# Attention results kept transposed, their sums inverted as a 32-column tile

### What does this kernel compute?

```python
def _L0_xattn_ref(x, cross_input, ...):          # 16 heads of 16 channels
    ...
    y = einsum('bhqk,bhkd->bhqd', softmax(att), v)            # causal, 512 keys
    ...
    y = y + einsum('bhqk,bhkd->bhqd', softmax(attc), vc)      # cross, 1601 keys
    y = y.transpose(0, 2, 1, 3).reshape(B, T, C)
    return y @ Wp + bp
x = x + tanh(g_xattn[0]) * _L0_xattn_ref(_layernorm(x), ctx_512, ...)
```

### Which lines change?

OUT events, their transposes and their R buffers are gone. O stays [channel, token], one tile for both kinds of attention. SyncE copies the four heads' rows of sums from O into DC, 32 columns on each of 128 partitions, ahead of the load of item n + 2; VectorE inverts DC into RI at the eighth key tile of the next item; SyncE writes RI to DRAM, waits for it, and reads it back into RD, each head's 1,024 inverses on that head's 32 partitions. GpSimd multiplies O by RD and adds the two kinds, and the sum is stored as [channel, token]. ScalarE's next copy of OP waits for GpSimd's product, as O has one buffer. The mix stage loads y already transposed, so its transposes go and ScalarE and VectorE split it in one instruction each; the PSUM that comes free makes a second `xt`.

```diff
-        O = [r_.sb(f"O{k}", [P, T]) for k in range(2)]
-        den = r_.sb("den", [P, 2, QT, G])
-        yk = [r_.sb(f"y{k}", [P, QT, G, D]) for k in range(2)]
-        ysum = [r_.sb(f"ysum{u}", [P, QT, GC]) for u in range(2)]
+        O = r_.sb("O", [P, 2, T])
+        DC, RD = r_.sb("DC", [P, 32]), r_.sb("RD", [P, 2, T])
+        RI = r_.sb("RI", [P, 32])
+        yk, yT = r_.sb("yk", [P, 2, T]), [r_.sb(f"yT{u}", [P, T]) for u in range(2)]
...
-                    if (s, half) == (1, 0) and n:
-                        ev.append(("OUT", n - 1, SELF))
                     if (s, half) == (2, 1):
                         ev.append(("SHIFT", n, SELF))
-                    if (s, half) == (CTXT + 1, 0):
-                        ev.append(("OUT", n, CROSS))
+                    if (s, half) == (7, 0) and n:
+                        ev.append(("RCP", n - 1))
...
+                def sums(n):
+                    sp.wait_ge(s_oe, 2 * (n + 1))
+                    if n >= 1:
+                        sp.wait_ge(s_ri, n)
+                    for h in range(G):
+                        sp.dma_start(DC[32 * h:32 * h + 32, :], O[32 * h + D:32 * h + D + 1, :, :]).then_inc(s_dc, 16)
+                def reciprocals(n):
+                    sp.wait_ge(s_ri, n + 1)
+                    sp.dma_start(RC[n], RI[:, :]).then_inc(s_rc, 16)
+                    sp.wait_ge(s_rc, 16 * (n + 1))
+                    if n >= 1:
+                        sp.wait_ge(s_ym, n)
+                    sp.dma_start(RD[:, :, :], RC[n].rearrange("(h o j) c -> h o (j c)", h=G, o=1).to_broadcast([G, 32, 2 * T])
+                                 ).then_inc(s_rd, 16)
                 def store(n):
                     sp.wait_ge(s_ya, n + 1)
-                    sp.dma_start(YS[n // NG, :, :, n % NG * GC:(n % NG + 1) * GC], ysum[n % 2][:, :, :]).then_inc(s_yst[n % 2], 16)
+                    sp.dma_start(YT[n], yT[n % 2][:, :]).then_inc(s_yst[n % 2], 16)
...
                 for n in range(NI):
+                    if n >= 1:
+                        sums(n - 1)
                     if n + 2 < NI:
                         load(n + 2)
                         load_values(n + 2)
@@ -575,9 +596,13 @@
                                      ).then_inc(s_xr, 16)
                     shift_rows(n, SELF)
                     if n >= 1:
-                        store(n - 1)
+                        reciprocals(n - 1)
                     if n + 1 < NI:
                         shift_rows(n + 1, CROSS)
+                    if n >= 1:
+                        store(n - 1)
+                sums(NI - 1)
+                reciprocals(NI - 1)
                 store(NI - 1)
                 for u in range(2):
...
+                def output(n):
+                    pool.wait_ge(s_rd, 16 * (n + 1))
+                    pool.tensor_tensor(yk[:, :, :], O[:, :, :], RD[:, :, :], ALU.mult).then_inc(s_ym, 1)
+                    pool.wait_ge(s_ym, n + 1)
+                    if n >= 2:
+                        pool.wait_ge(s_yst[n % 2], 16 * (n // 2))
+                    pool.tensor_tensor(yT[n % 2][:, :], yk[:, 0, :], yk[:, 1, :], ALU.add).then_inc(s_ya, 1)
                 for n in range(NI):
                     if n + 1 < NI:
                         values(n + 1)
+                    if n >= 1:
+                        output(n - 1)
...
-                    pool.wait_ge(s_drain, slot["OUT", n, SELF] + 1)
-                    if n >= 2:
-                        pool.wait_ge(s_yst[n % 2], 16 * (n // 2))
-                    pool.tensor_tensor(ysum[n % 2][:, :, :].rearrange("p t c -> p (t c)"),
-                                       yk[0][:, :, :, :].rearrange("p t h d -> p (t h d)"),
-                                       yk[1][:, :, :, :].rearrange("p t h d -> p (t h d)"), ALU.add).then_inc(s_ya, 1)
+                output(NI - 1)
...
-                def output(n, kind, buf):
-                    t = buf[:, 0, :].rearrange("p (q h e) -> p q h e", q=QT, h=G)
-                    dve.reciprocal(den[:, kind], t[:, :, :, D]).then_inc(s_rc, 1)
-                    dve.wait_ge(s_rc, 2 * n + (2 if kind == SELF else 1))
+                def invert(n):
+                    dve.wait_ge(s_dc, 16 * G * (n + 1))
                     if n >= 1:
-                        dve.wait_ge(s_ya, n)
-                    dk = bcast(den[:, kind].rearrange("p q (h o) -> p (q h) o", o=1), D, 2)
-                    dve.tensor_tensor(yk[kind][:, :, :, :].rearrange("p q h d -> p (q h) d"),
-                                      t[:, :, :, 0:D].rearrange("p q h d -> p (q h) d"), dk, ALU.mult
-                                      ).then_inc(s_drain, 1)
+                        dve.wait_ge(s_rc, 16 * n)
+                    dve.reciprocal(RI[:, :], DC[:, :]).then_inc(s_ri, 1)
...
-                        act.activation(O[kind_of(e[2])][:, :], OP[:, :], ACT.Copy).then_inc(s_oe, 1)
+                        if e[1] >= 1:
+                            act.wait_ge(s_ym, e[1])
+                        act.activation(O[:, kind_of(e[2]), :], OP[:, :], ACT.Copy).then_inc(s_oe, 1)
...
-                    else:
-                        pe.wait_ge(s_oe, 2 * n + (1 if e[2] == CROSS else 2))
-                        for q in range(QT):
-                            ins = pe.transpose(buf[:, 0, q * P:(q + 1) * P], O[e[2]][:, q * P:(q + 1) * P], idf[:, :])
...
-        tp = r_.ps("tp", [P, KC, T])
         op = r_.ps("op", [P, QT, C])
-        comb, bias, xt = r_.ps("comb", [P, KC, IW]), r_.ps("bias", [P, KC]), r_.ps("xt", [P, T])
+        comb, bias, xt = r_.ps("comb", [P, KC, IW]), r_.ps("bias", [P, KC]), [r_.ps(f"xt{c}", [P, T]) for c in range(KC)]
...
-                        sp.wait_ge(s_T, b - 1)
-                    sp.dma_start(y[b % 2][:, :, :], YS[b]).then_inc(s_y[b % 2], 16)
+                        sp.wait_ge(s_yL, b - 1)
+                    for g in range(NG):
+                        sp.dma_start(y[b % 2][64 * (g % 2):64 * (g % 2) + 64, g // 2, :],
+                                     YT[b * NG + g].rearrange("(h e) t -> h e t", h=G)[:, 0:D, :]).then_inc(s_y[b % 2], 16)
...
-                        for c in range(KC):
-                            dve.wait_ge(s_yH, KC * b + c + 1)
-                            dve.tensor_tensor(yL[b % 2][:, c, :], tp[:, c, :], yH[b % 2][:, c, :].bitcast(F32), ALU.subtract
-                                              ).then_inc(s_yL, 1)
+                        dve.wait_ge(s_yH, b + 1)
+                        dve.tensor_tensor(yL[b % 2][:, :, :], y[b % 2][:, :, :], yH[b % 2][:, :, :].bitcast(F32), ALU.subtract
+                                          ).then_inc(s_yL, 1)
...
-                        act.wait_ge(s_T, b + 1)
+                        act.wait_ge(s_y[b % 2], 16 * NG * (b // 2 + 1))
                         if b >= 2:
                             act.wait_ge(s_op, 2 * (b - 1))
-                        for c in range(KC):
-                            act.activation(yH[b % 2][:, c, :], tp[:, c, :], ACT.Copy).then_inc(s_yH, 1)
+                        act.activation(yH[b % 2][:, :, :], y[b % 2][:, :, :], ACT.Copy).then_inc(s_yH, 1)
...
-                    if e[0] == "A":
-                        b = e[1]
-                        pe.wait_ge(s_y[b % 2], 16 * (b // 2 + 1))
-                        if b:
-                            pe.wait_ge(s_yL, KC * b)
-                        for c in range(KC):
-                            for t in range(QT):
-                                ins = pe.transpose(tp[:, c, t * P:(t + 1) * P], y[b % 2][:, t, c * P:(c + 1) * P], idf[:, :])
-                        ins.then_inc(s_T, 1)
...
-                        if n:
-                            pe.wait_ge(s_xL, n)
+                        if n >= KC:
+                            pe.wait_ge(s_xL, n - KC + 1)
                         if b > R.HB:
                             pe.wait_ge(R.s_gate, R.gate(0, R.NRO + 1))
                         for t in range(QT):
-                            ins = pe.transpose(xt[:, t * P:(t + 1) * P], XR[:, QT * b + t, c * P:(c + 1) * P], idf[:, :])
+                            ins = pe.transpose(xt[c][:, t * P:(t + 1) * P], XR[:, QT * b + t, c * P:(c + 1) * P], idf[:, :])
```

More of the change, by code:

```diff
@@ L400, in _, with stage_attend @@
                 body(B - 1, False)
-def stage_attend(nc, a, QS, KS, VS, YS, XS, XR, idf, idm, mqm):
+def stage_attend(nc, a, QS, KS, VS, YT, RC, XS, XR, idf, idm, mqm):
     with ExitStack() as ctx:
@@ L435, in stage_attend @@
         s_xs, s_xr, s_one = r_.sem("xs"), r_.sem("xr"), r_.sem("one")
-        (s_cst, s_v, s_st, s_ex, s_msk, s_av, s_fill, s_drain, s_oe, s_ya, s_pm, s_sr, s_rc) = (
-            r_.sem(n) for n in ("cst", "v", "st", "ex", "msk", "av", "fill", "drain", "oe", "ya", "pm", "sr", "rc"))
+        (s_cst, s_v, s_st, s_ex, s_msk, s_av, s_fill, s_drain, s_oe, s_ya, s_pm, s_sr, s_ri) = (
+            r_.sem(n) for n in ("cst", "v", "st", "ex", "msk", "av", "fill", "drain", "oe", "ya", "pm", "sr", "ri"))
```

(62 more changed lines are left out.)

### Where does the old version spend its time?

How to read it: one execution, slowest core, us unless ns; L and a number is a source line. 1 busy time by engine, 2 the same in 40 slices (tenths; PEclk the granted TensorE clock), 3 DMA queues, 4 the chain that set the end, 5 groups by cost and what they waited for, 6 DMA issues and landing times. The chain is left out here.

```text
span 2707.2 us, 55064 instructions
## 1 busy us (share of the span) xinstructions
PE 2456.9 (91%) x20166; PEld 1486.9 (55%) x20166; DVE 1931.2 (71%) x3190; ACT 1575.7 (58%) x3345; POOL 468.7 (17%) x538
## 2 busy tenths in 40 slices
PE   5883899999999999999999999967789999999897
PEld 5873344444444444444444444356678887887775
DVE  5874888888888888888888888345443565554647
ACT  3441377777777777777777777733224442543443
POOL 1001110101010101010100000031440414513514
PEclk9997699999999999999999999967799999999998
DMA  6999757575747474747474744052222421421533
GB/s 218 402 373 265 100 83 101 74 103 68 105 66 99 72 100 64 107 64 96 75 95 75 95 70 69 8 173 78 88 88 89 139 87 67 145 78 64 168 106 101
DMA packets 164963, 305.70 MB, mean 113 GB/s; under 512 B 45608, under 2 KB 112335, under 8 KB 156367
## 3 DMA queue, kind: packets, MB, share of 16 engines
q1 hardware_dynamic: 152430, 268.79, 48.1%
q0 software_dynamic: 12288, 33.57, 4.0%
HBM read 165.13 MB, written 127.68 MB: 108 GB/s over the span
## 5 line engine op out<-in xcount | busy, mean ns | idle before, releaser
L683 ACT ACTIVATE at_P<-at_ST 128x512 f32<-128x512 f32 (+4 forms) x2176 | 1095.5, 559 | 408.4 <-PE at_ST L726 386.4
L637 DVE TENSOR_REDUCE at_part<-at_R 128x2 f32<-128x804 f32 x1024 | 975.7, 994 | 130.8 <-PE at_R L714 123.8
L741 PE MATMUL at_OP<-at_P,at_V 128*32 128x256 f32 x8192 | 644.3, 385 | 15.8 <-ACT at_O L691 12.9
L726 PE MATMUL at_ST<-at_Q,at_K 64*128 64x512 f32 (+4 forms) x2176 | 524.5, 456 | 5.6 <-ACT at_P L683 5.6
L714 PE MATMUL at_R<-at_K,at_Q 64*128 64x402 f32 x2048 | 421.0, 400 | 53.0 <-DMA at_Q<-at_zero 39.0
L726 PEld LDWEIGHTS at_ST<-at_Q,at_K 64*128 64x128 f32 (+1 forms) x2176 | 215.3, 181 | 333.8 <-ACT at_P L683 314.2
L714 PEld LDWEIGHTS at_R<-at_K,at_Q 64*128 64x128 f32 x2048 | 197.8, 188 | 229.2 <-issue 102.1
L741 PEld LDWEIGHTS at_OP<-at_P,at_V 128*32 128x32 f32 x8192 | 163.4, 108 | 264.2 <-ACT at_P L683 182.2
L616 POOL TENSOR_SCALAR_AFFINE_SELECT at_P<-at_P 128x512 f32<-128x512 f32 x128 | 81.2, 635 | 1096.7 <-ACT at_P L683 1096.7
L634 DVE TENSOR_REDUCE at_mx<-at_R 128x2 f32<-128x256 f32 (+3 forms) x256 | 209.8, 821 | 43.0 <-PE at_R L707 40.8
L1633 DVE TENSOR_TENSOR ex_ab<-ex_bank,ex_sg 128x256 f32<-128x256 f32 x148 | 62.8, 424 | 214.1 <-ACT ex_sg L1716 194.0
(11 more groups left out here) (233 smaller groups left out, 3792.3 us busy)
## 6 DMA issues: line engine op xcount, KB each, us to landing
at_K<-k_parts SPq DMA_DIRECT2D x192, 264.1 KB, 9.2
k_parts<-pj_kpart SPq DMA_DIRECT2D x32, 800.5 KB, 8.4
at_Q<-q_parts SPq DMA_DIRECT2D x384, 64.0 KB, 9.7
ex_xb<-sorted SPq DMA_DIRECT2D x148, 128.0 KB
expert_rows<-ex_rb SPq DMA_DIRECT2D x148, 128.0 KB
v_items<-pj_vbuf SPq DMA_DIRECT2D x32, 544.0 KB, 6.9
at_vraw<-v_items SPq DMA_DIRECT2D x32, 544.0 KB, 17.0
q_parts<-pj_qpart SPq DMA_DIRECT2D x32, 512.0 KB, 9.4
```

Of the source, the lines that this page charges most:

```text
L637: dve.tensor_reduce(part[:, :, p, q, c], buf[:, :, 0:XC], AX.X, ALU.max).then_inc(s_drain, 1)
L683: act.activation(Pt[(NKT * n + s) % NP][0:rows, h, c0:T], ST[(NST * n + s * G + h) % NB][0:rows, c0:T], ACT.Exp, scale=SCALE).then_inc(s_e ...
L726: pe.matmul(ST[t % NB][0:rows, c0:T], K[n % NU][half, p, keys], Q[n % NU][half, kind, p, c0:T], start=True, stop=True).then_inc(s_st, 1)
L741: ins = pe.matmul(OP[32 * h:32 * h + 2 * D, at], V[n % 2][0:rows, key_tile(s), h, :], Pt[(NKT * n + s) % NP][0:rows, h, at], start=s in (0 ...
```

### What were the times without the change?

| | |
|---|---|
| time, median of 3 (us) | 2707.09 |
| profiled execution, its own time (us) | 2709.09 |
| its span (us) | 2707.2 |
| granted TensorE clock, mean | 0.949 |
| TensorE busy | 2456.9 us (91%) |
| VectorE busy | 1931.2 us (71%) |
| ScalarE busy | 1575.7 us (58%) |
| GpSimd busy | 468.7 us (17%) |
| TensorE / VectorE / ScalarE busy between 900 and 1100 us (attention) | 194.35 / 173.03 / 153.97 us |
| DMA engines' busy share in that stretch | 0.65 |
| TensorE / VectorE / ScalarE busy between 1800 and 1850 us (mix stage) | 39.16 / 22.79 / 16.54 us |
| granted clock there | 0.68 |

### Faster or slower?

Run time went up by 10.6%.

The kernel after took 2991.22 us (median of 9 runs, 2979.02 to 3009.99), the kernel before 2705.46 us in the runs beside it (median of 10): ratio 1.1062, 95% interval 1.1036 to 1.1089. That is 286 us slower.

A forecast was written before the change was run, and what follows sets the result against it. TensorE was taken to bound attention, busy 194 of 200 us. Stalls of about 125 us, less 40 and 15 saved, made some 70 us longer: 2780 us predicted, between 2670 and 2825, chance of slower 0.69.

The forecast's parts named there:

- The load starts about 7 us later, and the write of the inverses lands about 31 us after the copy: Attention, SyncE's queue: sums copied first delay the load some 7 us; the inverses' write lands about 31 us after ScalarE's copy.
- It lands late because it stands behind the load in a full queue: Attention: the inverses' write is issued behind the load, whose queue stays full until 28.5 us after the load began.
- Reading 512 KB back takes an estimated 4 us: Attention, chain after the write: reading the inverses back from DRAM, 512 KB, estimated at 4 us.
- The product takes four times 0.73 us, about 2.7: Attention, end of the chain: GpSimd's product, four times its present 0.73 us, about 2.7 us.
- Together 38 us against 35, a stall of about 4 us an item: Attention: chain of 38 us against about 35 between copies into O; 4 us times 31, about 125 us lost.
- Items that also load x are the odd ones: Attention: odd items, which also load x, stall 5 us; even items stall 3 us.
- 40 us saved by the transposes: Attention, TensorE: two groups of four transposes leave every item, about 1.2 us each item, 40 us over 32 items.
- 15 us saved in the mix stage: Mix stage: the transposes of y go, saving perhaps 15 us.
- The other side: the write passes the queue early and 2655 us are left: Attention: the inverses' write passes the queue within its slack, leaving only the savings, 2655 us; chance of faster 0.25.

### Why was the prediction wrong in size?

The direction was right, and so was the wait that causes it; the size was not: about 70 us slower (2780) was forecast, and 286 us were measured (2991 against 2705). Two steps failed: a reading priced at 4 us took over 8, and the slow clock behind each wait had no term at all.

The main cause: O, the tile that takes the attention's results out of PSUM, has one buffer, and since the change it is freed only when a chain of transfers and GpSimd's product are done. In the item followed below the chain ends 42.4 us after the copy into O that starts it, 6 us after TensorE has run out of work; over the kernel ScalarE's copy waited for that product 29 times, 186.7 us in all. With a second buffer for O (the product and the store moved to later places to fit it), and every transfer left in, the kernel took 2741.2 us, 250 of the 286 us less.

The chain, step by step, in an item of the changed kernel that begins with the end of the copy at 1077.6 us:

- *The load starts about 7 us later, and the write of the inverses lands about 31 us after the copy.* Right: the load started 2.6 us after the copy, where it had started 4.4 us before it, and the write had landed when the reading was issued at 1109.2, 31.6 us after the copy.
- *It lands late because it stands behind the load in a full queue.* Right in its time; of the reason, the full DMA engines are shown and the place in the queue is not. When GpSimd issued the same write on a queue of its own, it took 14.0 us to land in the median and not 10.9. What is full is the DMA engines (busy share about 1.0 for the load's 28 us), whichever queue they serve.
- *Reading 512 KB back takes an estimated 4 us.* This is the first step that failed, and the forecast named no row for it. It took 8.3 to 8.5 us, with little else on the DMA engines. Its outer dimension is the four heads, and the engines' busy share was 0.20 while it ran. As four transfers with an outer dimension of 32 rows it took 4.3 us, and the kernel 2871.2 us, 120 less.
- *The product takes four times 0.73 us, about 2.7.* Four times 0.73 is 2.9; it took 2.34 us.
- *Together 38 us against 35, a stall of about 4 us an item.* The product ended after 42.4 us, and TensorE waited 7.0 us there. The waits for O were 189.5 us over the kernel, against 125 us forecast.
- *Items that also load x are the odd ones.* They are every fourth (8 such loads in 32 items).

The second step that failed is one that the sum did not have: what a wait costs after it is over. After the wait of 7.0 us TensorE's granted clock was 0.50, and eight products with V took 1.08 us and not 0.64. How much that is in all, the stretches from the start of the span to the last copy into O show (TensorE's busy time with its instructions comes first after the length, its clock third from the end): the kernel before, the changed kernel, and the kernel with two buffers, the load first and the reading split by heads, where these waits are gone:

```profile
0.00:1757.50 1757.50, 1621.46 (x15316) 775.28 (x15316) 1430.23 (x1951) 1215.18 (x2383) 165.34 (x224) 0.97 0.63 117
0.00:2044.70 2044.70, 1712.00 (x15064) 795.75 (x15064) 1397.99 (x1856) 1218.63 (x2384) 253.95 (x255) 0.87 0.57 111
0.00:1710.20 1710.20, 1580.69 (x15064) 753.68 (x15064) 1397.57 (x1856) 1215.64 (x2384) 253.71 (x254) 0.97 0.69 133
```

The same 15,064 instructions were busy 131.3 us longer in the changed kernel, at a clock of 0.87 and not 0.97. With that the account closes. The last copy into O starts 287.2 us later: TensorE is idle 196.7 us more (332.7 against 136.0), works 131.3 us longer on what is left, and is rid of 40.8 us of transposes. The idle time is the 176.6 us more of waiting for O (189.5 less 12.9) and 23.9 us for row maxima that SyncE copied into Q late, behind the load, with some 4 us less elsewhere. Short waits had their price too: with two buffers alone TensorE waited at most 2.6 us at a time between 400 and 1700 us, and the same instructions were still busy 1613.0 us up to the last copy, 32 us more than 1580.7.

*40 us saved by the transposes.* Right, 40.8 us of TensorE's time: with two buffers, the load first, and the reading split by heads, the last copy into O starts at 1710.2 us and not at 1757.5, 47 us earlier, and the kernel takes 2669.0 us, 38 less than before the change.

*15 us saved in the mix stage.* The size is right there, and spent at its borders. From the first to the last of the stage's instructions shown here it took 146.4 us before the change (1772.9 to 1919.3) and takes 132.3 us after it (2078.5 to 2210.8). That the transposes of y are what it saves is argued: the second `xt` and a later start came with it, and no run separates them. Before and after:

```profile
L1242 PE MATMUL mx_comb<-mx_wg,mx_upT x64: 379/634/795, 1772.9 to 1882.9; 128*128 128x256 f32 x64
...
L1279 PE MATMUL mx_xt<-c_idf,c_XR x64: 270/421/448, 1794.3 to 1919.3; 128*128 128x128 f32 x64
```

```profile
L1257 PE MATMUL mx_comb<-mx_wg,mx_upT x64: 380/634/796, 2078.5 to 2181.3; 128*128 128x256 f32 x64
```

```profile
L1294 PE MATMUL mx_xt<-c_idf,c_XR x64: 270/273/421, 2104.9 to 2210.8; 128*128 128x128 f32 x64
```

But the last item's chain has no work to hide behind: from the last copy into O to the first of those matmuls it is 33.8 us and not 15.4. The prediction left that out. What follows the stage takes some 6 us more, and the cause of that is open.

*The other side: the write passes the queue early and 2655 us are left.* It did not: the write landed 31.6 us after the copy. But 2655 was a fair price for the savings, as the 2669 us of the kernel without the waits show.

### What carries over to other kernels?

When results take a new way out through DRAM, compare the whole chain, from the copy into a buffer until that buffer is free again, with the time to the next copy; if it is longer, a second buffer can be worth more than a step of it (here 250 us, against 120 us for the shorter reading). Price a wait of the bounding engine with the slow clock behind it: here 131 us came on top of some 200 us of waiting. And write a transfer that replicates rows so that its outer dimension is the many rows, not the few groups: it halved the reading here, and with two buffers and the load first it brought the row maxima behind the load in time again (2669.0 us and not 2833.5).

### What did the hardware show that was not expected?

- A transfer of 512 KB with an outer dimension of 4 took 8.3 to 8.5 us with little beside it and 22.7 us just ahead of a load, and the row maxima issued behind that load came 5.5 us late; as four transfers with an outer dimension of 32 it took 4.3 us, and 4.7 us just ahead of a load, with the row maxima in time.
- A second issuing queue did not make 16 KB quick beside a load: 14.0 us in the median on GpSimd's queue, 10.9 on SyncE's, 1.4 at best. It did land before the load's traffic ended, 23.2 us after the copy and not 31.6, but it had also been issued 11 us earlier.
- After a stretch of some 7 us with no work TensorE's granted clock was 0.50 for about 5 us of work: eight matmuls took 1.08 us and not 0.64. Up to the last copy into O the same work was 131 us longer, with a granted clock of 0.87 and not 0.97.
